# Scores of two heads in the two halves of TensorE's array, additions in the ring of the maxima, no loops

**Trace summary.** One profiled execution on the slowest core, in us unless ns is written; L12 is line 12 of the kernel. 1 busy time (PEld: TensorE's weight loads), 2 busy tenths in 40 slices (PEclk: granted clock), 3 DMA queues, 4 the chain that ended last, 5 costly groups with the idle time before them and its releaser, 6 DMA issues. The chain is left out here.

```text
span 3026.3 us, 51796 instructions
## 1 busy us (share of the span) xinstructions
PE 2531.6 (84%) x14694; PEld 1002.5 (33%) x14884; DVE 2078.2 (69%) x2915; ACT 1468.4 (49%) x2832; POOL 1935.8 (64%) x772
## 2 busy tenths in 40 slices
PE   8874488888888888888888888888888579999999
PEld 5541122222222222222222222222222146666665
DVE  5548688888888888888888888888884133333332
ACT  4440065656565565665665666565667422222211
POOL 3330188988898898898888888888899800111000
PEclk9995599999999999999999999999999879999999
DMA  6783101111111111111111111111100022211111
GB/s 201 236 243 96 46 24 52 35 45 37 50 52 31 43 38 50 38 47 45 35 48 38 46 52 31 43 39 48 52 13 11 30 71 69 68 59 56 55 56 42
DMA packets 189166, 179.23 MB, mean 59 GB/s; under 512 B 35136, under 2 KB 169664, under 8 KB 186560
## 3 DMA queue, kind: packets, MB, share of 16 engines
q1 hardware_dynamic: 188864, 175.57, 20.4%
HBM read 107.28 MB, written 67.63 MB: 58 GB/s over the span
## 5 line engine op out<-in xcount | busy, mean ns | idle before, releaser
L795 POOL TENSOR_TENSOR weights<-weights,decay_mul 128x1536 f32<-128x1536 f32 (+2 forms) x640 | 1805.8, 2853 | 385.5 <-ACT weights L771 384.3
L702 DVE TENSOR_REDUCE max_parts<-max_scores 128x2 f32<-128x1024 f32 (+3 forms) x1280 | 1315.5, 1060 | 250.6 <-PE max_scores L599 157.3
L771 ACT ACTIVATE weights<-scores 128x512 f32<-128x512 f32 (+3 forms) x1952 | 925.6, 513 | 923.1 <-PE scores L666 545.1
L666 PE MATMUL scores<-q_slots,k_slots 98*128 98x512 bf16 (+7 forms) x2370 | 708.2, 353 | 242.8 <-DVE weights L724 190.6
L641 PE MATMUL attended<-weights,v_heads 128*32 128x512 f32 (+3 forms) x5120 | 612.9, 551 | 14.4 <-POOL weights L795 13.6
L599 PE MATMUL max_scores<-k_slots,q_slots 64*128 64x512 bf16 (+3 forms) x2560 | 457.8, 368 | 168.7 <-DVE max_parts L702 114.4
L666 PEld LDWEIGHTS scores<-q_slots,k_slots 128*128 128x128 bf16 (+1 forms) x2560 | 211.3, 98 | 954.7 <-DVE weights L724 369.5
L724 DVE TENSOR_TENSOR weights<-scores,decay_add 128x512 f32<-128x512 f32 x608 | 402.6, 684 | 116.8 <-PE scores L666 79.0
L912 POOL TENSOR_TENSOR x_in<-x_in,bias_o 128x256 f32<-128x256 f32 x64 | 57.4, 930 | 504.3 <-DMA x_in<-L_attn_x 504.3
L761 ACT ACTIVATE weights<-weights 128x512 f32<-128x512 f32 (+1 forms) x448 | 351.2, 784 | 0.0
L599 PEld LDWEIGHTS max_scores<-k_slots,q_slots 64*128 64x128 bf16 x2560 | 116.8, 93 | 454.4 <-DVE max_parts L702 244.3
(11 more groups left out here) (66 smaller groups left out, 1267.0 us busy)
## 6 DMA issues: line engine op xcount, KB each, us to landing
q_slots<-q_pieces SPq DMA_DIRECT2D x768, 32.0 KB, 1.8
k_slots<-k_pieces SPq DMA_DIRECT2D x768, 32.0 KB, 1.8
v_ones<-v_tok SPq DMA_DIRECT2D x64, 256.0 KB, 3.2
v_heads<-v_ones SPq DMA_DIRECT2D x16, 1024.0 KB, 5.9
attn_rows<-out_rows SPq DMA_DIRECT2D x64, 256.0 KB, 2.5
q_pieces<-piece SPq DMA_DIRECT2D x64, 192.0 KB, 4.1
k_pieces<-piece SPq DMA_DIRECT2D x64, 192.0 KB, 3.3
x_tok<-L_attn_x SPq DMA_DIRECT2D x16, 512.0 KB, 5.2
```

What stands on the lines that cost most here:

```text
L666: last = nc.tensor.matmul(S[bank][:, c:TG], KA[parity][0:SCORE_ROWS[e], at, j * P:(j + 1) * P], QA[parity][0:SCORE_ROWS[e], q, at, c:TG], ...
L702: nc.vector.tensor_reduce(mpart[:, q, c, first:first + 9:8], M[n % 2][:, :, 0:width], mybir.AxisListType.X, ALU.max).then_inc(max_read, 1)
L771: nc.scalar.activation(W[:, s % PS, h, c:TG], S[bank][:, c:TG], ACT.Exp, scale=SCORE_SCALE).then_inc(exp_done, 1)
L795: nc.gpsimd.tensor_tensor(w, w, table(mul_t, s, heads), ALU.mult).then_inc(weighted, 1)
```

**Old kernel.**

- time, median of 3 runs: 3028.95 us (3028.65 to 3037.33)
- profiled execution: its own time, its span: 3028.12 us, 3026.3 us
- TensorE (PE) busy: 2531.6 us, 84%
- VectorE (DVE) busy: 2078.2 us, 69%
- GpSimd (POOL) busy: 1935.8 us, 64%
- ScalarE (ACT) busy: 1468.4 us, 49%
- GpSimd's multiplications, 640: 1805.8 us, 2853 ns each
- VectorE's maxima, 1280: 1315.5 us, 1060 ns each
- VectorE's additions, 608: 402.6 us, 684 ns each

**Computes.**

```python
Q, K, V = (proj(Wq, bq), proj(Wk, bk), proj(Wv, bv))        # B=4, H=16, N=2048, dk=16
scores = jnp.einsum('bhnd,bhmd->bhnm', Q, K) / jnp.sqrt(jnp.float32(dk))
decay = jnp.where(delta > 0, -0.25 * jnp.log(jnp.maximum(delta, 1.0)), 0.0)   # delta = query - key
scores = scores + jnp.where(j > i, -jnp.inf, decay)
attn = jax.nn.softmax(scores, axis=-1)
out = jnp.einsum('bhnm,bhmd->bhnd', attn, V)
x = x + out.transpose(0, 2, 1, 3).reshape(B, N, D) @ Wo + bo
x = x + ffn(layernorm(x))                                   # silu(x Wg) * (x Wu), then Wd
```

**Change tried.** The scores of two heads are made at once, one in each half of the array's rows: of each head four of the six products lie in the first 64 rows of one matmul, the other two and the two rows of the negative maximum in 34 rows of a second one. Where a step has additions they are now always of two heads (18 of the 28 full-width steps, 36 heads per item in place of 38); their scores go into the ring of the maxima, and one VectorE instruction adds both. The score banks serve ScalarE alone, and two of the three are taken at a time. The causal masks on TensorE are added in two half matmuls per head. Five steps of weights are kept in place of eight, and the values follow three steps behind in place of five. The loop over items is unrolled, so that every wait is on a constant.

```diff
-LAG = 5
-PS = 8
-TWO_ADDED = 10
+LAG = 3
+PS = 5
+ADD_STEPS = 18
+ORDER_ADDED, ORDER = "MSMP", "SMSMP"
+UNITS_BEFORE_ADD = 2
...
+ADDED = [s in spread([t for t in range(NS) if first_column(t) == 0], ADD_STEPS) for s in range(NS)]
...
+def ring_items(item, s):
+    out = list(PLAN[s]) if item < NG - 1 else []
+    if item >= 0 and ADDED[s]:
+        out.insert(min(UNITS_BEFORE_ADD, len(out)), ("add", s, None))
+    return out
...
+def step_order(item, s):
+    pattern = ORDER_ADDED if ADDED[s] else ORDER
+    counts = {"S": pool_heads(s) // 2, "M": RING_AT[item, s], "P": 1}
+    ...
...
-            def run(eng, slot):
-                with eng.Fori(0, NG // 2 - 1) as turn:
-                    ...
+            def mask(bank, cols, which, e):
+                for a in range(2):
+                    last = nc.tensor.matmul(bank[:, cols], halves[0][half(e), a, :], halves[which][half(e), a, :],
+                                            start=False, stop=(a == 1))
+            def pair_scores(item, s, pair, banks, masked):
+                for e in range(2):
+                    nc.tensor.matmul(banks[e][:, c:TG], K[half(e), 0, pair, keys], Q[half(e), q, 0, pair, c:TG],
+                                     start=True, stop=False)
+                for e in range(2):
+                    last = nc.tensor.matmul(banks[e][:, c:TG], K[rest(e), 1, pair, keys], Q[rest(e), q, 1, pair, c:TG],
+                                            start=False, stop=not masked)
+                if masked:
+                    for e in range(2):
+                        last = mask(banks[e], slice(c, c + P), 1, e)
+            def scores(item, s, pair):
+                n = exps_before(item, s) + 2 * pair
+                wait(pe, exp_done, n + 2 - SB)
+                pair_scores(item, s, pair, [S[(n + e) % SB] for e in range(2)], STEPS[s][1] >= 4 * STEPS[s][0]
+                            ).then_inc(scores_ready, 1)
+            def ring_entry(item, s, entry, n):
+                wait(pe, ring_read, n - 1)
+                bank = M[n % 2]
+                ...
+                else:
+                    last = pair_scores(item, s, 1, [bank[:, e, :] for e in range(2)], False)
+                last.then_inc(ring_ready, 1)
...
-                for place in range(ADDED[s]):
-                    h = score_order(s)[place]
-                    bank, _ = score_bank(parity, HG * s + place)
-                    dve.wait_ge(scores_ready, count(turn, parity, ITEMS, HG * s + place + 1))
-                    nc.vector.tensor_tensor(W[:, s % PS, h, c:TG], S[bank][:, c:TG], table(add_t, s, 1)[:, 0, :], ALU.add
-                                            ).then_inc(added, 1)
+            def add(item, s, n):
+                wait(dve, pv_done, NS * item + s - PS + 1)
+                dve.wait_ge(ring_ready, n + 1)
+                nc.vector.tensor_tensor(W[:, s % PS, 2:4, c:TG], M[n % 2][:, :, c:TG], table(add_t, s, 2), ALU.add
+                                        ).then_inc(ring_read, 1)
```

More of the change, by code:

```diff
@@ L69, in first_column, with spread, pool_heads @@
     return P * max(0, j - 4 * q)
[L72 to L103, removed]
+def spread(steps, n):
+    return {steps[(2 * i + 1) * len(steps) // (2 * n)] for i in range(n)}
+ADDED = [s in spread([t for t in range(NS) if first_column(t) == 0], ADD_STEPS) for s in range(NS)]
+def pool_heads(s):
+    return HG // 2 if ADDED[s] else HG
 def max_units(q):
@@ L109, in max_units @@
     for r in range(TT):
-        for pair in range(2):
+        for pair in range(PAIRS):
             for c in range(q + 1):
@@ L129, in plan_maxima @@
+    total = sum(load) + sum(cost(u) for _, u in pending)
+    done = 0.0
+    rows = []
     for s in range(NS):
         done += load[s]
[L131 to L140, removed]
@@ L141, in plan_maxima @@
-    assert not pending
-    return places
-PLAN = plan_maxima()
[L146 to L158, removed]
+        while rows and rows[0][0] <= s:
+            steps[s].append(("rows", rows.pop(0)[1], None))
@@ new lines, in plan_maxima @@
+        while pending and done < total * min(1.0, (s + 1) / (NS - 1)):
+            q, u = pending.pop(0)
+            steps[s].append(("unit", q, u))
+            done += cost(u)
+            if not pending or pending[0][0] != q:
+                steps[s].append(("stage", q, None))
+                rows.append((s + ROWS_DELAY, q))
+    assert not pending and not rows
+    return steps
+PLAN = plan_maxima()
+def ring_items(item, s):
[3 more added lines that the diff above has]
+    return out
@@ new lines, in takes_bank, with ring_number @@
+def takes_bank(entry):
+    return entry[0] != "stage"
+RING_AT = {}
+for _item in range(-1, NG):
+    for _s in range(NS):
+        RING_AT[_item, _s] = sum(takes_bank(e) for e in ring_items(_item, _s))
+RING_FIRST = {}
+_n = 0
+for _item in range(-1, NG):
+    for _s in range(NS):
+        RING_FIRST[_item, _s] = _n
+        _n += RING_AT[_item, _s]
+def ring_number(item, s, kind, what):
+    n = RING_FIRST[item, s]
+    for e in ring_items(item, s):
+        if e[:2] == (kind, what):
+            return n
+        n += takes_bank(e)
@@ new lines, with exps_before, lates_before @@
+EXPS = [pool_heads(s) for s in range(NS)]
+def exps_before(item, s):
+    return item * sum(EXPS) + sum(EXPS[:s])
+def lates_before(item, s):
+    return item * sum(ADDED) + sum(ADDED[:s])
+def step_order(item, s):
+    pattern = ORDER_ADDED if ADDED[s] else ORDER
+    counts = {"S": pool_heads(s) // 2, "M": RING_AT[item, s], "P": 1}
+    out, seen, given = "", {"S": 0, "M": 0, "P": 0}, {"S": 0, "M": 0, "P": 0}
+    for ch in pattern:
+        seen[ch] += 1
+        upto = (2 * counts[ch] * seen[ch] + pattern.count(ch)) // (2 * pattern.count(ch))
+        out += ch * (upto - given[ch])
+        given[ch] = upto
+    return out
@@ L161, in batches, with delayed @@
+def delayed(item, s, lag):
+    return (item, s - lag) if s >= lag else (item - 1, s - lag + NS)
 def batches(eng, batch):
@@ L457, in attend @@
         shift_dmas = 16 * 4
-        exps = exps_before(NS)
-        adds = added_before(NS)
         block = ctx.enter_context(nc.Block())
-        def run(eng, slot):
-            for s in range(CUT):
-                slot(0, 0, s)
-            with eng.Fori(0, NG // 2 - 1) as turn:
[L467 to L498, removed]
+        half = lambda e: slice(64 * e, 64 * e + 64)
+        rest = lambda e: slice(64 * e, 64 * e + REST)
         def table(t, s, heads):
@@ L530, in load_shift @@
+            def load_shift(item, q, entry):
+                sp.wait_ge(ring_read, entry + 1)
                 for e in range(2):
                     for w in range(2):
[L532 to L540, removed]
@@ L542, in slot @@
-            def slot(turn, parity, s):
-                q, j = STEPS[s]
[L544 to L555, removed]
-                    return
-                done = count(turn, parity, ITEMS, HG * (s + 1))
-                for g in range(GROUPS):
-                    if s == max(LAST[g], CUT):
-                        sp.wait_ge(scores_ready, done)
-                        load_q(turn * 2 + (parity + 2), parity, g)
-                if q == GROUPS - 1 and j % 4 == 3 and j < 4 * q:
-                    sp.wait_ge(scores_ready, done)
-                    load_k(turn * 2 + (parity + 2), parity, j // 4)
-                if s == NS - 1:
-                    load_k(turn * 2 + (parity + 2), parity, GROUPS - 1)
@@ new lines, in shifts, with step @@
+            def shifts(item, s):
+                for kind, q, _ in ring_items(item, s):
+                    if kind == "rows":
+                        load_shift(item + 1, q, ring_number(item, s, "rows", q))
+            def step(item, s):
+                q, j = STEPS[s]
+                before, t = delayed(item, s, LAG + 1)
+                if before >= 0 and t == LAST[STEPS[t][0]]:
+                    store_rows(before, STEPS[t][0])
+                    if t == NS - 1 and before + 2 < NG:
+                        load_v(before + 2)
+                shifts(item, s)
+                if item + 2 >= NG:
+                    return
+                if s == LAST[q]:
+                    sp.wait_ge(scores_ready, exps_before(item, s + 1) // 2)
+                    sp.wait_ge(ring_ready, RING_FIRST[item, s] + RING_AT[item, s])
+                    load_q(item + 2, q)
+                if q == GROUPS - 1 and j % 4 == 3:
+                    sp.wait_ge(scores_ready, exps_before(item, s + 1) // 2)
+                    sp.wait_ge(ring_ready, RING_FIRST[item, s] + RING_AT[item, s])
+                    load_k(item + 2, j // 4)
@@ L574, in _ @@
+            sp.dma_start(mul_t[:], tab_mul).then_inc(mul_loaded, 16)
             sp.dma_start(add_t[:], tab_add).then_inc(add_loaded, 16)
             for c in range(GROUPS):
-                load_q(1, 1, c)
-                load_k(1, 1, c)
+                load_q(1, c)
+                load_k(1, c)
             for i in range(2):
-                load_v(i, i)
```

(215 more changed lines are left out.)

187 lines of the change are left out of this document (50 added, 137 removed).

**After the run.** The edit saved 6.2% of the run time.

The kernel after takes 2843.48 us (median, 2842.02 to 2844.29) against 3029.84 us for the kernel before, measured beside it: ratio 0.938, 95% interval 0.9363 to 0.9396.

What follows compares the result with a forecast made beforehand. No engine was full; GpSimd, the fullest, set a floor of 113 us per item. Half of a 12 us wait returning, less GpSimd's addition, was put at 5 to 6 us per item, about 85 us over 16 items: 2945 us, range 2870 to 3055.

Steps and rivals of the forecast that it cites:

- about half of the 12 us to come back: Attention, TensorE's scores waiting behind VectorE's additions: about half of some 12 us per item returns, less what GpSimd adds.
- 2 us that GpSimd adds: Attention, GpSimd's multiplications per item: the new widths take 87.9 us in place of 85.7, 2 us more.
- No change: TensorE's score pair in attention: four half-array matmuls at 0.61 us against twice 0.30 us, so no change.
- I take no loss: Attention weight buffers: five with a lag of three steps still leave GpSimd some three steps queued, so no loss.
- The floor: Attention: GpSimd's work, 113 us per item, is the least time that an item can take.
- The forecast of a slower kernel: Attention: TensorE, nearly full, passes each wait on; an item takes 131 us, about 3075 us in all; chance of slower 0.23.

**Why the prediction was right in kind and wrong in size.**

The direction and the place were right: the additions had kept score banks from ScalarE. The time, 2843 us, was 100 us lower than the 2945 us forecast, and the steps failed as follows. In what follows "whole-array" scores are those of before, one matmul of 98 or 128 rows per head; "half-array pairs" are those of the change.

- **The main cause is the move of VectorE's additions out of the score banks into the ring of the maxima; its gain was mis-sized by half.** The prediction priced the wait of TensorE for these additions at 12 us per item and took "about half of the 12 us to come back", less 2 us that GpSimd adds, on the thought that the wait would turn up again in the ring. (It wrote 5 to 6 us per item; half of 12 less 2 is 4.) With the loop unrolled alone the kernel took 3013 us; with the ring as well, but still with whole-array scores and the old lag and buffers, 2862 us. That is 151 us, or 9.4 us for each of 16 items. Nearly all of the wait went, and little of it came back in the ring: ahead of the scores of ScalarE, TensorE's idle time fell from 12.9 us per item (unrolled) to 3.4 us, and ahead of the ring's matmuls it rose from 5.4 to 6.4 us. GpSimd's idle time fell from 14.6 to 2.6 us. VectorE had enough slack (it was busy 193 us of 230 before) to serve both kinds of entry from one ring. With the additions put back in the score banks of the changed kernel it took 3089 us, so the rest of the change gains nothing without this (there two engines share banks taken in pairs, so that run does not price the ring); splitting each addition in two inside the ring left it at 2845 us, so it is not the fewer and wider additions. What is not shown is that the ring would do it alone: with it came the order of the engines' instructions, the plan of the maxima, 36 added heads for 38, and score banks taken in pairs, and these were not run apart.
- **GpSimd's idle time went also where no addition stood in the way.** The prediction counted only the waits behind additions. Two of GpSimd's longest waits in the kernel before stood elsewhere:

```profile
1022.91 18.29 POOL L795 TENSOR_TENSOR weights<-weights,decay_mul 128x1536 f32<-128x1536 f32 x6 [3.23 <-ACT weights L771]
...
1048.77 27.43 POOL L795 TENSOR_TENSOR weights<-weights,decay_mul 128x1536 f32<-128x1536 f32 x9 [2.88 <-ACT weights L771]
```

  Each follows a multiplication of 512 columns, which is over in 1.3 us; from its start to the end of the wait TensorE's matmuls stood still for additions not at all in the first case and 0.35 us in the second. Such a pair of waits came in each item, 6.1 of the 15.7 us that GpSimd idled; with the ring, whole-array scores and the old lag and buffers the two are 0.4 and 0.9 us. What changed shows in the time from the end of ScalarE's last exponential for a multiplication to its start (600 to 1600 us, median): 0.36 us before, and never a second step ready for GpSimd; 2.7 us with the ring, as above; 2.8 us in the changed kernel. That this queue carries GpSimd over such places is a reading of these numbers; no run tests it by itself.
- **"No change" for a score pair on TensorE was wrong.** The prediction compared busy times, 0.61 us for four half-array matmuls of 512 columns and twice 0.30 us for two whole ones (the 0.30 is 624.2 us over 2091 matmuls of all widths; two of 512 columns show 0.60 us below). With the lag and buffers of before, the kernel took 2862 us with whole-array scores and 2828 us with half-array pairs: 34 us. These busy times don't hold what the switch between the two shapes costs; starts of successive groups show it. In the timeline of the run with the ring and whole-array scores:

```profile
1206.51 0.60 PE L584 MATMUL scores<-q_slots,k_slots 98*128 98x512 bf16 x2
1206.95 0.60 PE L584 MATMUL max_scores<-q_slots,k_slots 98*128 98x512 bf16 x2
...
1211.41 0.61 PE L584 MATMUL scores<-q_slots,k_slots 98*128 98x512 bf16 x2
1211.95 0.39 PE L602 MATMUL max_scores<-k_slots,q_slots 64*128 64x512 bf16 x2
```

  Two whole-array scores followed by two more take 0.44 us from start to start; followed by half-array maxima they take 0.54 us. In the changed kernel four half-array matmuls followed by maxima take 0.45 us (1202.54 to 1202.99). So each change of shape costs about 0.10 us, and pairs of the maxima's shape save it. All of that run bears it out (420 to 2040 us, medians): after matmuls of 512 columns the next start came 0.31 to 0.32 us later across a change, in either direction, and 0.22 to 0.23 us later from whole to whole. The busy times of the five engines in the same 1620 us, first of that run, then with half-array pairs and the same lag and buffers:

```profile
420.00:2040.00 1620.00, 1472.22 (x10581) 444.19 (x10580) 1447.56 (x1521) 1041.15 (x2017) 1584.01 (x554) 1.00 0.17 46
420.00:2040.00 1620.00, 1401.04 (x14857) 469.47 (x14855) 1484.35 (x1562) 1066.12 (x2073) 1619.83 (x566) 1.00 0.17 47
```

  TensorE (the first) was busy 1472 us for 554 multiplications of GpSimd, then 1401 us for 566. That the changes of shape alone make the 34 us is not shown: the masks became half-array matmuls in the same step. The Trainium skill, in "TensorEngine Tiling (Array Packing)", section Tiling Modes, says that a change of tiling mode drains the engine; this trace agrees in the later start (0.54 against 0.44 us), and does not itself show a drain.
- **"I take no loss" from the shorter lag was wrong by 16 us.** The prediction argued that five buffers with a lag of three leave GpSimd "a queue of some three steps". They left it 1.6 on average, counted at its starts with the step that it begins (600 to 1600 us), and it ran dry once per item, for 1.00 us, at the place of the 3.23 us wait above. With a lag of five and eight buffers 3.2 steps stood ready, the changed kernel took 2827.8 us in place of 2843.5, and GpSimd was busy 230.00 us of 230.
- **The loop was not in the sum at all.** Unrolled alone, the kernel before took 3013 us for 3035: 22 us. The 34.5 us in 1820 that TensorE's scores had waited for "issue" (no release that the profile shows) were gone.
- **The floor was about right.** GpSimd's 113 us per item were 114.6 us, and its 2048-column operation 4.55 us for 4.54 extrapolated. The prediction computed the floor, noted that GpSimd idled 17 us per item, and then stopped some 10 us short of the floor. An item now takes 115.6 us.
- The forecast of a slower kernel, TensorE passing each wait on, did not come true: TensorE's idle time ahead of scores is now 80 us of 1620, and GpSimd idles only 14.2 us of them.

**What to carry to other kernels.**

When two engines drain one ring of banks and the producer runs in order, the later reader can starve the other, as VectorE did here; try giving each reader its own ring, and letting the late reader share a ring with work that it does anyway. Once you take away a wait behind which the busiest engine idles, compute what the others could do without it: here they all stayed below that engine's busy time (113 us per item, against at most 107), a queue formed ahead of it, and 12.0 of its 14.6 us idle per item came back, not half. Count that queue before you cut buffers: 1.6 steps were not enough here, 3.2 were. Price a change of TensorE's shapes by the starts of successive groups, not by their busy times.

**What the runs showed of the hardware that was not expected.**

Changing between whole-array and half-array matmuls of 512 columns put the next start about 0.10 us later, in either direction (0.31 to 0.32 us after the last matmul's start against 0.22 to 0.23 us). GpSimd can run through a whole item, 40 multiplications in 114.62 us, without a gap, while VectorE is busy 90% of the time beside it (207.50 us of 230). And the wait of the score weight loads for "issue" said little: it totalled 299.3 us in the kernel before and 287.7 us with its loop unrolled, in stretches of equal length, while the kernel took 22 us less.
